# A four-layer selective-scan kernel: the product with C, the state sum and the gate move from VectorE and TensorE to GpSimd, and the scan's drive moves to PSUM

## The chip, the cores and the metric

The kernel runs on one core of one Trainium2 chip. Its engines are named here as the profile names them: PE (TensorE's matmuls; PEld its weight loads), DVE (VectorE), ACT (ScalarE), POOL (GpSimd) and SP (SyncE, which here only issues transfers). The metric is the device time of one launch in microseconds. A difference of 0.2% (about 10 us) is about what a measurement of this kernel can tell from no change.

## The reference

An input `x` of 64 images, 2048 channels and 24 by 12 pixels goes through four layers of the same form (with a group normalisation and a residual connection around each, which this change does not touch; one layer's core is shown). All is float32.

```python
xp  = x.reshape(B, C, 3, H // 3, 3, W // 3).mean(axis=(3, 5))       # 9 tokens an image
tok = layernorm(xp.reshape(B, C, 9).transpose(0, 2, 1) @ pe_w + pe_b) * ln_g + ln_b
xs, z = split(tok @ in_w)                        # 1536 channels each
xc  = silu(conv3(xs) + conv_b)
d_r, Bp, Cp = split(xc @ xproj_w)                # 48, 16 and 16 columns
delta = softplus(d_r @ dtproj_w + dtproj_b)
dA  = exp(delta[..., None] * A)                  # 16 states a channel
dBu = delta[..., None] * Bp[:, :, None, :] * xc[..., None]
s   = dA_i * s + dBu_i                           # over the 9 tokens
y   = sum over the states of s * C_i
y   = (y + xc * D_param) * silu(z)
out = resize_bilinear(y @ out_w)                 # 3x3 back to 24x12
```

## The kernel before

Three phases follow one another. The first (statistics) reads all of `x` and reduces each image to nine numbers a channel. The second (`layers`) runs the four layers on those numbers alone. The third (`apply`) reads `x` again, adds the interpolated result and writes the output.

In `layers` the 64 images are two halves of 32, with 288 tokens each (`TOK`). The work is cut into slots: one slot runs the recurrence of one half in one layer, and beside it the back part of the other half's previous recurrence (the `out` products and the residual sums) and the front part of that half's next one (normalisations, `pe`, `in`, convolution, `xp`, `dt`). There are eight slots with a recurrence, a start before them (front part alone) and an ending after them (back part alone). A slot has 48 steps (`STEPS`): 12 blocks of 128 channels (`m`) times 4 groups of 4 states (`q`). A step handles a tile of 128 by 1152 (4 states by 288 tokens).

One step on DVE: `drive` writes weights times B into a tile of `st` (L1090), the scan runs over it in place (L1102), the result is multiplied by C (L1106), and `halve` adds two of its four states to the other two (L1112). PE then adds the rest by multiplying with an identity and accumulating in `y_ps` (`state_sum`, L811, two matmuls of 288 columns a step). Once a block, DVE makes the weights `wt` (L1086) and `gated` applies D, `y_ps` and the gate (L1121, L1126); once in four blocks it turns the result into modes (nine instructions, L262 to L1135 or L1133). The last of these instructions raises `yhat_ready`, on which the next slot's `out` products wait.

Every engine has its own program in a fixed order, with semaphores between them. `BACK_STEP`, `PE_STEP`, `IN_STEP`, `Z_STEP` and `DT_STEP` say in which step PE makes which product; ACT and DVE take the parts of the other half in the steps that follow from these. PE's products go to four banks in turn (`mm_free`). Their weights go through a ring of two buffers (`wring`), loaded by SP in the order of use. GpSimd computes nothing: its queue issues the loads and stores of the residual (`lds`), of the pooled values (`ld`), and of B and C (`bc`). Two instructions of one engine of which the second needs the first have a semaphore wait between them (`o.link`).

Of the kernel before, what the change touches and what calls it, by code (L numbers as in the profile page):

```python
# [13 lines left out]
P = 128  # L14
# [22 lines left out]
NQ = 4  # L37
NS = STATE // NQ
NDA, NST = 2, 4
# [36 lines left out]
def constants():  # L76
# [21 lines left out]
    con[:, C_EN:C_EN + T] = e / n  # L98
# [12 lines left out]
BACK_STEP = [0, 1, 2, 4, 5, 6, 7, 9, 10, 11, 12, 13, 14, 15, 17, 18]  # L111
# [15 lines left out]
GATE_STEP = 2  # L127

assert all((m - NZ + 1) * NQ + GATE_STEP < n < (m + 1) * NQ + GATE_STEP - 2 for m, n in enumerate(Z_STEP))

# [6 lines left out]
class Plan:  # L137
# [4 lines left out]
    def __init__(self, back, here, front):  # L142
        self.steps = []
        for n in range(STEPS):
            todo = []
            if back:
# [8 lines left out]
            if here:  # L155
                todo += [("z", m) for m in on(n, Z_STEP)]
            self.steps.append(todo)
# [3 lines left out]
        self.chunk = {e: i for i, e in enumerate(self.chunks)}  # L161

# [323 lines left out]
def layers(nc, sb, ps, sem, con_d, vec_d, pe_d, in_d, xp_d, dt_d, out_d, pr_d, s_d, bc_d, cperp):  # L486
# [23 lines left out]
    wt = sb("wt", [P, TOK], F32)  # L510
# [22 lines left out]
    bc_full = [sem(f"bc_full{q}") for q in range(NQ)]  # L533
# [16 lines left out]
    dA_free = [sem(f"dA_free{q}") for q in range(NDA)]  # L550
    driven = sem("driven")
    sc_ready = sem("sc_ready")
    sc_used = [sem(f"sc_used{q}") for q in range(NST)]
    y_free = [sem(f"y_free{i}") for i in range(2)]
    yhat_ready = sem("yhat_ready")
    cgrp_sum = sem("cgrp_sum")
    pool_steps = sem("pool_steps")
# [4 lines left out]
    GROUPS = KI // MT  # L562

# [51 lines left out]
    with nc.Block() as block:  # L615
        @block.sync
        def _(sp):
            def finished(t, e):
# [5 lines left out]

            def run(t):
                plan = t.plan
                for n, e in enumerate(plan.chunks):
                    kind, i = e
                    if e == ("xp", 0):

                        if t.here is not None:
                            sp.wait_ge(mm_done, t.made("dt", KI - 1))
                        sp.dma_start(dtw[:], row(dt_d, t.front, 0)).then_inc(dtw_full, 16)

                    if n >= 2:
                        sp.wait_ge(*finished(t, plan.chunks[n - 2]))
                    elif plan is ENDING:
                        sp.wait_ge(mm_done, t.products + t.rounds - 2 * (1 - n))
                    elif plan is not FIRST:
                        sp.wait_ge(xp_done, 2 * t.s + n + 1)  # L640
# [3 lines left out]
                    sp.dma_start(wring[:, n % 2, 0:src.shape[1]], src).then_inc(w_full[n % 2], 16)  # L644
            each_slot(run, sp.Fori)

        @block.gpsimd
        def _(pool):
            pool.dma_start(con[:], con_d).then_inc(con_full, 16)

            def move(dst, src):

                pool.sem_inc(pool_steps, 1)
                return pool.dma_start(dst, src)

            def load_s(h, c):
                move(lds[:, c % 2, :], s_d[h, c]).then_inc(s_full[c % 2], 16)

            def load_pr(h, c):
                for a, buf in ((1, ldp[c % 2]), (0, ldr[c % 2])):  # L660
                    move(buf.rearrange("p (g n) -> p g n", n=PACK),
                         pr_d[h * HG:(h + 1) * HG, :, a, c * PACK:(c + 1) * PACK].rearrange("g p n -> p g n")
                         ).then_inc(pr_full[c % 2], 16)

            def state(t, s, h):

                front = t.front is not None
                if front:

                    if t.back is not None:  # L670
                        pool.wait_ge(yhat_ready, FREE + s - 1)
                    src = vec_d[t.front] if isinstance(t.front, int) else vec_d[bass.ds(t.front, 1)].rearrange("a p n -> (a p) n")
                    move(vec[:, h, :], src).then_inc(vec_full, 16)
                load_s(h, 0)
                load_s(h, 1)
                if front:

                    if t.here is not None:
                        pool.wait_ge(h_ready, s)
                    load_pr(h, 0)  # L680
                    load_pr(h, 1)
                for c in range(CHUNKS):
                    if t.back is not None:

                        for k, uses in enumerate(t.used("out", c * JC + JC - 1)):
                            pool.wait_ge(mm_free[k], FREE + uses)
                        move(s_d[h, c], lds[:, c % 2, :]).then_inc(s_stored[c % 2], 16)

                        pool.wait_ge(s_stored[c % 2], ((s - 2) * 2 + c // 2 + 1) * 16)
                    if front:  # L690

                        pool.wait_ge(r_sum, s * CHUNKS + c + 1)
                        pool.wait_ge(ge_done, s * CHUNKS + c + 1)
                    if c + 2 < CHUNKS:
                        load_s(h, c + 2)
                        if front:
                            load_pr(h, c + 2)

            def spread(s, h):

                pool.wait_ge(dbc_ready, s + 1)
                move(bc_d[h], dbc[RANK:DBC, :]).then_inc(bc_stored, 16)
                pool.wait_ge(bc_stored, (s + 1) * 16)
                for q in range(NQ):

                    if not isinstance(s, int) or s > 0:
                        pool.wait_ge(sc_ready, s * STEPS - NQ + q + 1)
                    for a in range(2):
                        r = slice(a * STATE + q * NS, a * STATE + (q + 1) * NS)
                        move(bc[:, r, :], bc_d[h, r, :].unsqueeze(0).broadcast_to([P, NS, TOK])).then_inc(bc_full[q], 16)  # L710

            def run(t):
                state(t, t.s + 1, 1 - t.h)
                if t.front is not None:
                    spread(t.s + 1, 1 - t.h)
# [3 lines left out]
        def _(pe):  # L719
            for q in range(NST):  # L720
                pe.sem_inc(sc_used[q], FREE)
# [58 lines left out]
            def norm_sums(s, h, n):  # L780
                for c in on(n, SUM_STEP):
# [3 lines left out]
                    for j in range(JC):  # L785
                        pe.matmul(gm_ps, blk, pv[:, :, j, :, 0], start=(c == 0 and j == 0),
                                  stop=(c == CHUNKS - 1 and j == JC - 1))
                    pe.wait_ge(r_sq, s * CHUNKS + c + 1)
                    rv = chunk4(ldr[c % 2])
                    for j in range(JC):  # L790
                        ins = pe.matmul(ge_ps, blk, rv[:, :, j, :], start=(c == 0 and j == 0),
                                        stop=(c == CHUNKS - 1 and j == JC - 1))
# [10 lines left out]
            def state_sum(s, n):  # L803

                m, q = n // NQ, n % NQ
                if q == 0:

# [580 lines left out]
```

## Time and profile before

| what | value |
|---|---|
| median of 3 runs | 4924.68 us (4922.99 to 4928.85) |
| the profiled execution, its own time | 4921.04 us |
| its span, first to last instruction | 4919.4 us |
| busy share of the span: DVE, PE, ACT, POOL | 85%, 71%, 30%, 3% |

An engine's busy share is a mean over the three phases, which have different limits. The stretches of the span, in microseconds from its start: statistics up to about 808, the start of the layers to 997, eight slots to 4075, the ending to 4178, and the third phase to the end. Busy PE is modelled by the profiler, and does not mean that PE is at its peak. In views of instructions, a row has the line, engine, operation, output and inputs with their shapes and the count, then the busy time and the mean of one in ns.

### The profile page before, as it was taken

How to read it: one execution, taken by the hardware profiler on the slowest of the kernel's cores; microseconds unless marked ns; L12 is line 12 of the kernel's file. 1: busy time of each engine (PE TensorE's matmuls, PEld its weight loads, DVE VectorE, ACT ScalarE, POOL GpSimd, SP SyncE). 2: the span in 40 equal slices, each digit the busy share in tenths (PEclk: the TensorE clock that was granted, in tenths of full speed). 3: DMA queues.
4: the chain of work that ended last, by engine and by line, in shares of the span. 5: the costliest groups of instructions: out<-in, count | busy, mean ns of one | idle time of the engine just before them, and what ended most of it. 6: DMA issues, size and time to landing. Idle time of an engine off the chain costs nothing. (4 is left out here: it accounts for less than half of the span.)

```text
span 4919.4 us, 43429 instructions
## 1 busy us (share of the span) xinstructions
PE 3513.3 (71%) x14146; PEld 2533.5 (51%) x14146; DVE 4173.4 (85%) x4316; ACT 1465.4 (30%) x2513; POOL 169.4 (3%) x271
## 2 busy tenths in 40 slices
PE   7677672757588778779769769868877738655554
PEld 6555562535466556557547547646655526322332
DVE  7999995289999999999999999999999991665554
ACT  5454450143333343333333343333333320000000
POOL 0000000010010010000000000001000000000000
PEclk9888886868899889989889889989988858555555
DMA  6545542231152143243234225215213203999999
GB/s 275 235 180 237 205 203 91 76 123 65 45 197 89 67 161 113 71 139 129 70 126 149 73 84 174 91 45 191 96 66 129 102 13 122 407 423 423 423 423 398
DMA packets 153597, 827.17 MB, mean 168 GB/s; under 512 B 12097, under 2 KB 14273, under 8 KB 139073
## 3 DMA queue, kind: packets, MB, share of 16 engines
q1 hardware_dynamic: 85136, 535.02, 28.8%
q0 software_dynamic: 34480, 138.89, 8.1%
q10 hardware_dynamic: 33792, 151.00, 7.4%
q8 instruction: 87, 1.43, 0.1%
q14 instruction: 102, 0.83, 0.1%
HBM read 640.54 MB, written 184.32 MB: 168 GB/s over the span
## 5 line engine op out<-in xcount | busy, mean ns | idle before, releaser
L1102 DVE TENSOR_TENSOR_SCAN st<-dA,st 128x1152 f32<-128x1152 f32 x384 | 979.2, 2550 | 6.7 <-ACT dA L911 3.8
L911 ACT ACTIVATE dA<-xy,neg_a 128x256 f32<-128x256 f32 x1536 | 649.5, 496 | 819.7 <-DVE st L1102 815.8
L732 PE MATMUL mm_ps<-us,wring 128*128 128x288 f32 x3072 | 789.4, 416 | 73.4 <-DVE us L1133 61.9
L732 PEld LDWEIGHTS mm_ps<-us,wring 128*128 128x128 f32 x3072 | 599.3, 196 | 251.3 <-issue 58.8
L732 PE MATMUL mm_ps<-hid,wring 128*128 128x288 f32 x2304 | 633.2, 434 | 127.9 <-ACT hid L879 57.1
L367 PE MATMUL sums<-xb,st_con 128*128 128x288 f32 x2048 | 535.5, 427 | 205.0 <-DMA xb<-x_dram 205.0
L811 PE MATMUL y_ps<-st,con 128*128 128x288 f32 x1536 | 493.1, 452 | 208.5 <-DVE st L1112 208.3
L732 PEld LDWEIGHTS mm_ps<-hid,wring 128*128 128x128 f32 x2304 | 466.0, 204 | 280.8 <-issue 81.2
L367 PEld LDWEIGHTS sums<-xb,st_con 128*128 128x128 f32 x2048 | 410.3, 201 | 329.8 <-issue 211.3
L1321 DVE TENSOR_TENSOR xa<-xa,acc 128x1152 f32<-128x1152 f32 x256 | 336.4, 1350 | 268.5 <-DMA xa<-x_dram 253.6
L1275 PE MATMUL acc<-ap_spread,turned 9*128 9x288 f32 x2048 | 323.5, 737 | 297.7 <-DVE xa L1321 273.3
L1090 DVE TENSOR_TENSOR st<-bc,wt 128x1152 f32<-128x1152 f32 x384 | 514.0, 1339 | 7.7 <-PE y_ps L811 2.8
L1106 DVE TENSOR_TENSOR st<-st,bc 128x1152 f32<-128x1152 f32 x384 | 518.7, 1351 | 0.3
L811 PEld LDWEIGHTS y_ps<-st,con 128*128 128x128 f32 x1536 | 313.1, 209 | 342.4 <-DVE st L1112 186.1
L732 PE MATMUL mm_ps<-xy,wring 128*128 128x288 f32 x1536 | 399.6, 421 | 92.6 <-DVE xy L1025 92.6
L732 PEld LDWEIGHTS mm_ps<-xy,wring 128*128 128x128 f32 x1536 | 303.6, 198 | 183.0 <-issue 73.6
L1275 PEld LDWEIGHTS acc<-ap_spread,turned 9*128 9x128 f32 x2048 | 127.9, 296 | 483.0 <-DVE xa L1321 450.9
L382 ACT ACTIVATE junk<-xb 128x2304 f32<-128x2304 f32 x128 | 271.6, 2122 | 164.2 <-DMA xb<-x_dram 157.6
L1112 DVE TENSOR_TENSOR st<-st 128x576 f32<-128x576 f32 x384 | 291.0, 758 | 13.2
L859 ACT ACTIVATE ld<-ld 128x1152 f32<-128x1152 f32 x32 | 37.2, 1163 | 404.2 <-DVE ld L1002 404.2
L984 DVE TENSOR_TENSOR lds<-lds,mm_ps 128x288 f32<-128x288 f32 x128 | 57.5, 449 | 110.0 <-PE mm_ps L732 108.3
L767 PE MATMUL ln_ps<-us,wring 128*80 128x288 f32 x192 | 67.4, 524 | 111.3 <-DVE us L1069 111.3
(158 smaller groups left out, 3072.7 us busy)
## 6 DMA issues: line engine op xcount, KB each, us to landing
xb<-x_dram SPq DMA_DIRECT2D x64, 2304.0 KB, 14.1
xa<-x_dram SPq DMA_DIRECT2D x64, 2304.0 KB, 49.1
out_dram<-xa ACTq DMA_DIRECT2D x64, 2304.0 KB, 35.2
wring<-outw_dram SPq DMA_DIRECT2D x128, 768.0 KB, 4.4
wring<-inp_dram SPq DMA_DIRECT2D x96, 768.0 KB, 4.4
wring<-pe_dram SPq DMA_DIRECT2D x48, 1024.0 KB, 4.8
ld<-pr_scratch POOLq DMA_DIRECT2D x64, 576.0 KB, 7.8
bc<-bc_scratch POOLq DMA_DIRECT2D x64, 576.0 KB, 8.5
```

What stands on the lines that cost most here:

```text
L367: ins = pe.matmul(sums[:, i % 2, c, 0:JC * 6 * W], con[:, C_ID:C_ID + P], v[:, c, :, k, :], start=(k == 0), stop=(k == 3))
L382: act.activation(junk[:, 0:half], xb[:, i, n * half:(n + 1) * half], ACT.Square, accum_out=sumsq[:, bass.ds(g * QB + i, 1), n:n + 1]).then ...
L732: ins = pe.matmul(mm_ps[:, k, 0:TOK], lhs(n), rhs(n), start=(n == 0), stop=(n == ksteps - 1))
L767: ins = pe.matmul(xp_ps[0:DBC, 0:TOK], w[:, n * DBC:(n + 1) * DBC], us[:, hf, m * TOK:(m + 1) * TOK], start=(m == 0), stop=(m == KI - 1))
L811: ins = pe.matmul(y_ps[:, m % 2, 0:TOK], ident, st[:, n % NST, t * TOK:(t + 1) * TOK], start=(q == 0 and t == 0), stop=(q == NQ - 1 and t ...
L911: ins = act.activation(v, d, func, bias=bias, scale=neg_a[:, h, a:a + 1])
L1090: dve.tensor_tensor(v, bc[:, q * NS:(q + 1) * NS, :], wt[:].unsqueeze(1).broadcast_to([P, NS, TOK]), ALU.mult).then_inc(driven, 1)
L1102: dve.tensor_tensor_scan(buf, dA[:, n % NDA, :], buf, 0.0, ALU.mult, ALU.add).then_inc(dA_free[n % NDA], 1)
L1106: o.done(dve.tensor_tensor(v, v, bc[:, STATE + q * NS:STATE + (q + 1) * NS, :], ALU.mult))
L1112: dve.tensor_tensor(v[:, 0:NS // 2], v[:, 0:NS // 2], v[:, NS // 2:NS], ALU.add).then_inc(sc_ready, 1)
L1275: ins = pe.matmul(acc[:, e, i, 0:PIX], turned[rows, k, j * P:(j + 1) * P], spread[rows, :], start=True, stop=True)
L1321: dve.tensor_tensor(v, v, acc[:, e, :, 0:PIX], ALU.add).then_inc(acc_read, 1)
```

## The change

DVE writes the drive of each step to a tile in PSUM (`drive_ps`, three banks) and scans from there into one of three `st` tiles instead of four. The weights `wt` are made for four blocks at once. Multiplying by C (`weigh`), adding the groups of states (`add`, into the new tile `yacc`), halving twice, adding the D term and gating (`gate`) are all done by GpSimd, eleven dependent instructions a block. ACT makes the D term in place (`skips`). The identity products on PE, `halve` and `gated` go. The mode transform is done three steps after a group of four blocks, for the last group in step 1 of the next slot, and its factor 0.5 is moved into a constant. All transfers that GpSimd's queue issued are issued by SP, between the weight loads. PE makes the `z` products first in their step, and all lists of steps are new: `out` starts in step 2 instead of 0, and `xp` comes in step 42 instead of 45. To free PSUM banks, `gm_ps` shares a bank with `ln_ps`.

```diff
-NDA, NST = 2, 4
+NDA, NST = 2, 3
...
-    con[:, C_EN:C_EN + T] = e / n
+    con[:, C_EN:C_EN + T] = 0.5 * e / n
...
-BACK_STEP = [0, 1, 2, 4, 5, 6, 7, 9, 10, 11, 12, 13, 14, 15, 17, 18]
+YHAT_STEP = 1
+MODES_STEP = 3
+SKIP_STEP = 1
+BACK_STEP = [2, 3, 4, 5, 6, 7, 8, 9, 11, 12, 13, 14, 16, 17, 18, 19]
...
-PE_STEP = [GN_STEP + n for n in (2, 3, 5, 6, 8, 9)]
+PE_STEP = [GN_STEP + n for n in (2, 3, 4, 6, 7, 8)]
...
-IN_STEP = [LN_STEP + n for n in (3, 4, 5, 5, 6, 8, 9, 10, 10, 11, 11, 12)]
+IN_STEP = [LN_STEP + n for n in (3, 3, 4, 4, 5, 6, 6, 7, 7, 8, 8, 9)]
...
-Z_STEP = [n for n in (3, 8, 16, GN_STEP + 1, GN_STEP + 7, LN_STEP + 7) for _ in range(2)]
+Z_STEP = [n for n in (0, 10, 15, GN_STEP, LN_STEP, LN_STEP + 2) for _ in range(2)]
...
-    wt = sb("wt", [P, TOK], F32)
+    yacc = sb("yacc", [P, NS * TOK], F32)
...
-    y_ps = ps("y_ps", [P, 2, 512], F32)
-    gm_ps = ps("gm_ps", [P, 512], F32)[:, 0:HB]
     ln_ps = ps("ln_ps", [P, 512], F32)
+    gm_ps = ln_ps[:, 512 - HB:512]
+    drive_ps = ps("drive_ps", [P, 3 * 512], F32)[:, 0:NS * TOK]
...
+            def store_s(t, s, h, c):
+                for k, uses in enumerate(t.used("out", c * JC + JC - 1)):
+                    after(mm_free[k], FREE + uses)
+                sp.dma_start(s_d[h, c], lds[:, c % 2, :]).then_inc(s_stored[c % 2], 16)
+            def load_next(t, s, h, c):
+                if t.back is not None:
+                    after(s_stored[c % 2], ((s - 2) * 2 + c // 2 + 1) * 16)
+                if t.front is not None:
+                    after(r_sum, s * CHUNKS + c + 1)
+                    after(ge_done, s * CHUNKS + c + 1)
+                if c + 2 < CHUNKS:
+                    load_s(h, c + 2)
+                    if t.front is not None:
+                        load_pr(h, c + 2)
...
+                    if n == 2 and t.here is not None:
+                        spread(t.s, t.h)
+                    if n == 2 and plan is not FIRST:
+                        load_first(t, s, h)
+                    if n >= 2:
+                        state_upto(t, s, h, plan.at[n - 2], done)
...
+            def weigh(s, n):
+                m, q = n // NQ, n % NQ
+                v = st[:, n % NST, :].rearrange("p (n t) -> p n t", t=TOK)
+                to = v if q else yacc[:].rearrange("p (n t) -> p n t", t=TOK)
+                if m == 0:
+                    pool.wait_ge(c_full[q], (s + 1) * 16)
+                pool.wait_ge(scanned, s * STEPS + n + 1)
+                pool.tensor_tensor(to, v, bc[:, STATE + q * NS:STATE + (q + 1) * NS, :], ALU.mult).then_inc(weighted, 1)
+            def add(s, n):
+                pool.wait_ge(weighted, s * STEPS + n + 1)
+                if n % NQ > 1:
+                    pool.wait_ge(added, adds(s, n - 1))
+                pool.tensor_tensor(yacc[:], yacc[:], st[:, n % NST, :], ALU.add).then_inc(added, 1)
+            def gate(t, m):
+                s, u = t.s, us[:, t.h, m * TOK:(m + 1) * TOK]
+                pool.wait_ge(added, adds(s, m * NQ + NQ - 1))
+                pool.tensor_tensor(yacc[:, 0:half], yacc[:, 0:half], yacc[:, half:2 * half], ALU.add).then_inc(y_halved, 1)
+                pool.wait_ge(y_halved, s * KI + m + 1)
+                pool.tensor_tensor(yacc[:, 0:TOK], yacc[:, 0:TOK], yacc[:, TOK:2 * TOK], ALU.add).then_inc(y_summed, 1)
+                pool.wait_ge(y_summed, s * KI + m + 1)
+                pool.wait_ge(skips, s * KI + m + 1)
+                pool.tensor_tensor(u, u, yacc[:, 0:TOK], ALU.add).then_inc(y_skipped, 1)
+                k, uses = t.bank("z", m)
+                pool.wait_ge(mm_free[k], FREE + uses + 1)
+                pool.wait_ge(y_skipped, s * KI + m + 1)
+                pool.tensor_tensor(u, u, zs[:, m % NZ, :], ALU.mult).then_inc(gated, 1)
...
+                    if here and n % NQ == SKIP_STEP:
+                        m = n // NQ
+                        u = us[:, t.h, m * TOK:(m + 1) * TOK]
+                        act.wait_ge(driven, t.s * STEPS + m // MT * MT * NQ + 1)
+                        act.activation(u, u, ACT.Identity, bias=0.0, scale=vec[:, t.h, V_D + m:V_D + m + 1]).then_inc(skips, 1)
...
+                    o.link(dve.tensor_tensor(wt, xy[:, h, some], us[:, h, some], ALU.mult))
...
+                if n > 0 or not isinstance(s, int) or s > 0:
+                    dve.wait_ge(scanned, s * STEPS + n)
+                w = wt[:, m % MT * TOK:(m % MT + 1) * TOK]
+                dve.tensor_tensor(drive_ps.rearrange("p (n t) -> p n t", t=TOK), bc[:, q * NS:(q + 1) * NS, :],
+                                  w.unsqueeze(1).broadcast_to([P, NS, TOK]), ALU.mult).then_inc(driven, 1)
...
             def recurrence(s, h, n):
+                drive(s, h, n)
+                dve.wait_ge(dA_ready, s * STEPS + n + 1)
+                if n >= NST or not isinstance(s, int) or s > 0:
+                    if (n - NST) % NQ == 0:
+                        dve.wait_ge(weighted, s * STEPS + n - NST + 1)
+                    else:
+                        dve.wait_ge(added, adds(s, n - NST))
                 dve.wait_ge(driven, s * STEPS + n + 1)
-                dve.tensor_tensor_scan(buf, dA[:, n % NDA, :], buf, 0.0, ALU.mult, ALU.add).then_inc(dA_free[n % NDA], 1)
-                if n + 1 < STEPS:
-                    drive(s, h, n + 1)
-                dve.wait_ge(dA_free[n % NDA], FREE + s * (STEPS // NDA) + n // NDA + 1)
-                o.done(dve.tensor_tensor(v, v, bc[:, STATE + q * NS:STATE + (q + 1) * NS, :], ALU.mult))
+                dve.tensor_tensor_scan(st[:, n % NST, :], dA[:, n % NDA, :], drive_ps, 0.0, ALU.mult, ALU.add).then_inc(scanned, 1)
+            def modes(s, h, g):
+                dve.wait_ge(gated, s * KI + (g + 1) * MT)
...
-                        halve(n)
-                        if n % NQ == GATE_STEP and n > NQ:
-                            gated(t, s, h, n // NQ - 1)
+                        if n % (MT * NQ) == MODES_STEP and n > MT * NQ:
+                            modes(s, h, n // (MT * NQ) - 1)
```

## Rows read from the trace of the kernel before

**Rows 1.** Busy time of each engine in three stretches: a slot, the last slot, the ending.

```profile
core 0: us, PE busy (x) PEld busy (x) DVE busy (x) ACT busy (x) POOL busy (x), PEclk, DMA share, GB/s
...
2148.00:2534.00 386.00, 304.85 (x1156) 229.57 (x1156) 363.49 (x346) 132.15 (x262) 16.29 (x25) 0.88 0.32 109
...
3690.00:4075.00 385.00, 241.80 (x804) 167.75 (x803) 368.09 (x326) 118.69 (x249) 10.05 (x19) 0.74 0.22 78
4075.00:4178.00 103.00, 94.60 (x384) 73.51 (x383) 7.26 (x16) 0.00 (x0) 3.20 (x6) 0.96 0.41 142
```

**Rows 2.** One line's instructions: durations min/median/max, first and last start.

```profile
L1133 DVE TENSOR_TENSOR us<-us,con x8: 1358/1359/1360, 1376.6 to 4073.2; 128x1152 f32<-128x1152 f32 x8
```

**Rows 3.** Groups of DVE instructions by line and shape, whole span.

```profile
L1102 DVE TENSOR_TENSOR_SCAN st<-dA,st 128x1152 f32<-128x1152 f32 x384 | 979.2, 2550 | 6.7 <-ACT dA L911 3.8 <-DVE us L1126 2.3
L1106 DVE TENSOR_TENSOR st<-st,bc 128x1152 f32<-128x1152 f32 x384 | 518.7, 1351 | 0.3
L1090 DVE TENSOR_TENSOR st<-bc,wt 128x1152 f32<-128x1152 f32 x384 | 514.0, 1339 | 7.7 <-PE y_ps L811 2.8
L1321 DVE TENSOR_TENSOR xa<-xa,acc 128x1152 f32<-128x1152 f32 x256 | 336.4, 1350 | 268.5 <-DMA xa<-x_dram 253.6 <-PE acc L1275 14.7
L1112 DVE TENSOR_TENSOR st<-st 128x576 f32<-128x576 f32 x384 | 291.0, 758 | 13.2
...
L1086 DVE TENSOR_TENSOR wt<-xy,us 128x288 f32<-128x288 f32 x96 | 41.7, 434 | 8.0 <-issue 5.6 <-DMA bc<-bc_scratch 2.4
```

**Rows 4.** DVE in order of time: start, duration, instruction; one slot's steps.

```profile
2192.53 2.55 DVE L1102 TENSOR_TENSOR_SCAN st<-dA,st 128x1152 f32<-128x1152 f32 x1
2195.00 1.33 DVE L1090 TENSOR_TENSOR st<-bc,wt 128x1152 f32<-128x1152 f32 x1
2196.25 1.35 DVE L1106 TENSOR_TENSOR st<-st,bc 128x1152 f32<-128x1152 f32 x1
2197.63 0.76 DVE L1112 TENSOR_TENSOR st<-st 128x576 f32<-128x576 f32 x1
2198.31 2.55 DVE L1102 TENSOR_TENSOR_SCAN st<-dA,st 128x1152 f32<-128x1152 f32 x1
...
2213.85 0.51 DVE L1121 SCALAR_TENSOR_TENSOR us<-us,vec,y_ps 128x288 f32<-128x288 f32 x1
2214.39 0.46 DVE L1126 SCALAR_TENSOR_TENSOR us<-us,zs 128x288 f32<-128x288 f32 x1
2214.97 0.46 DVE L984 TENSOR_TENSOR lds<-lds,mm_ps 128x288 f32<-128x288 f32 x1
```

**Rows 5.** Groups of DVE and PE instructions, one slot (2148 to 2534).

```profile
L1001 DVE TENSOR_TENSOR xy<-ld,lds 128x1152 f32<-128x1152 f32 x4 | 5.4, 1358 | 0.8 <-DVE lds L984 0.5
...
L1069 DVE SCALAR_TENSOR_TENSOR us<-xy,us 128x3456 f32<-128x3456 f32 x1 | 3.8, 3757 | 3.7 <-ACT xy L891 3.7
...
L262 DVE TENSOR_TENSOR xy<-us 128x384 f32<-128x384 f32 x3 | 2.1, 687 | 0.1
...
L262 DVE TENSOR_TENSOR us<-xy 128x384 f32<-128x384 f32 x3 | 1.7, 567 | 0.1
...
L811 PE MATMUL y_ps<-st,con 128*128 128x288 f32 x185 | 56.5, 434 | 10.5 <-DVE st L1112 10.5
```

**Rows 6.** PE in order of time: one `z` pair, one `out` product.

```profile
2293.47 5.98 PE L732 MATMUL mm_ps<-hid,wring 128*128 128x288 f32 x24
...
2300.26 5.98 PE L732 MATMUL mm_ps<-us,wring 128*128 128x288 f32 x24
```

**Rows 7.** DVE around the last scan of the last slot, in time order.

```profile
4060.03 2.56 DVE L1102 TENSOR_TENSOR_SCAN st<-dA,st 128x1152 f32<-128x1152 f32 x1
...
4068.20 0.69 DVE L262 TENSOR_TENSOR xy<-us 128x384 f32<-128x384 f32 x1
```

**Rows 8.** Transfers by line: count, KB each, median us from issue to landing.

```profile
wring<-outw_dram SPq DMA_DIRECT2D x128, 768.0 KB, 4.4
...
ld<-pr_scratch POOLq DMA_DIRECT2D x64, 576.0 KB, 7.8
```

More of the change, by code:

```diff
@@ L145, in __init__ @@
             todo = []
+            if here:
+                todo += [("z", m) for m in on(n, Z_STEP)]
             if back:
@@ L161, in __init__ @@
         self.chunk = {e: i for i, e in enumerate(self.chunks)}
+        self.at = [n for n, todo in enumerate(self.steps) for e in todo if e in self.chunk]
         assert len(self.chunks) % 2 == 0
@@ L532, in layers @@
     bc_stored = sem("bc_stored")
-    bc_full = [sem(f"bc_full{q}") for q in range(NQ)]
+    b_full = [sem(f"b_full{q}") for q in range(NQ)]
+    c_full = [sem(f"c_full{q}") for q in range(NQ)]
     mm_done = sem("mm_done")
@@ new lines, in load_first @@
+            def load_first(t, s, h):
+                load_s(h, 0)
+                load_s(h, 1)
+                if t.front is not None:
+                    if t.here is not None:
+                        after(h_ready, s)
+                    load_pr(h, 0)
+                    load_pr(h, 1)
+                    if t.back is not None:
+                        after(yhat_ready, FREE + s - 1)
+                    src = vec_d[t.front] if isinstance(t.front, int) else vec_d[bass.ds(t.front, 1)].rearrange("a p n -> (a p) n")
+                    sp.dma_start(vec[:, h, :], src).then_inc(vec_full, 16)
@@ new lines, in state_upto, with spread, states @@
+            def state_upto(t, s, h, step, done):
+                for c in range(CHUNKS):
+                    if ("store", c) not in done and step >= CHUNK_STEP[c]:
+                        done.add(("store", c))
+                        if t.back is not None:
+                            store_s(t, s, h, c)
+                    if ("next", c) not in done and step >= SUM_STEP[c]:
+                        done.add(("next", c))
+                        load_next(t, s, h, c)
+            def spread(s, h):
+                after(dbc_ready, s + 1)
+                sp.dma_start(bc_d[h], dbc[RANK:DBC, :]).then_inc(bc_stored, 16)
+                after(bc_stored, (s + 1) * 16)
+                again = not isinstance(s, int) or s > 0
+                def states(r, full):
+                    sp.dma_start(bc[:, r, :], bc_d[h, r, :].unsqueeze(0).broadcast_to([P, NS, TOK])).then_inc(full, 16)
+                for q in range(NQ + 1):
+                    if q < NQ:
+                        if again:
+                            after(driven, s * STEPS - NQ + q + 1)
+                        states(slice(q * NS, (q + 1) * NS), b_full[q])
+                    if q > 0:
+                        if again:
+                            after(weighted, s * STEPS - NQ + q)
+                        states(slice(STATE + (q - 1) * NS, STATE + q * NS), c_full[q - 1])
@@ L665, in state @@
[L665 to L710, printed above, removed]
@@ L716, in _ @@
+            def run(t):
+                if t.here is not None:
+                    for n in range(STEPS):
+                        weigh(t.s, n)
+                        if n % NQ:
+                            add(t.s, n)
+                        if n % NQ == NQ - 1:
+                            gate(t, n // NQ)
             each_slot(run, pool.Fori)
@@ L820, in run @@
                         project(t, e)
-                    if t.here is not None and n > 0:
-                        state_sum(t.s, n - 1)
-                if t.here is not None:
-                    state_sum(t.s, STEPS - 1)
             each_slot(run, pe.Fori)
```

144 lines of the change are left out of this document (52 added, 92 removed).

## The prediction

> **What bounds the kernel now.** I read the table of stretches first. In a slot of 386 us DVE is busy for 363 and PE for 305; in the last slot, which has no front part, DVE is busy for 368 of 385 while PE falls to 242, and the slot is no shorter [rows 1]. So DVE sets the slots, and the change touches almost nothing outside them. The length of a slot comes from the line that ends each recurrence: its eight instances start from 1376.6 to 4073.2 us, so seven periods of 385.2 us [rows 2]. Then the groups by line: four instructions a step, 384 of each, are most of DVE's time [rows 3]. Last the order of time: in a plain step one scan starts 5.78 us after the other (2192.53 to 2198.31), and nothing is idle between [rows 4]. Of 48 steps that is 277 us; the other 108 are the gates, the other half's work and some 20 us of waits.
>
> **DVE after the change.** The multiplication by C and the halving leave the step; drive and scan stay, but now each waits for the other. A dependent instruction starts 0.03 us after its forerunner's end (L1106 at 2196.25 lasts 1.35, L1112 starts 1.38 later), an independent one 0.08 before it (L1090 lasts 1.33, L1106 starts 1.25 later) [rows 4]. So drive and scan take 1.34 + 0.03 + 2.55 + 0.03 = 3.95 us [rows 3, 4] in place of 5.78: 48 x 1.83 = 88 us a slot. The two gate instructions go: 12 times 2213.85 to 2214.97, 1.12 us [rows 4], 13 us. Twelve `wt` of 0.434 (5.2 us) become three of 1152 columns at 1.36 (4.1) [rows 3, 5], 1 us. DVE falls by 102 to 283 us a slot, its present waits included. No row shows DVE writing to PSUM. The nearest is one that reads an operand of 1152 columns there: 1350 ns, beside 1351 with both in SBUF [rows 3]. I take nothing for it; if the write cost one more link of 0.13 a step, that would be 6 us a slot.
>
> **PE.** The identity products go: 56.5 of its busy 304.9 us [rows 1, 5]. The rest, 248, and its present idle 81 (386 - 305) [rows 1] make 329. A `z` pair takes 5.98 us [rows 6], and three of the six pairs now come where PE waits for normalisations, which fills 18 of the idle time: 312. That is a floor for the chain from one slot's modes over `out`, `pe`, `in` and `xp` to the next slot's step sizes. It leaves DVE at 283 unable to go below about 312. The D term on ACT is twelve short instructions a slot on an engine that is busy for 132 of 386 us [rows 1], and costs nothing.
>
> **SP's queue.** It takes over about 26 transfers a slot, in line with the weight loads. Twice a slot a weight load is queued behind two loads of 576 KB that land after 7.8 us; with its own 4.4 [rows 8] that is 12.2, against an `out` product of 5.98 us [rows 6] that PE works on meanwhile. PE waits 6.2 us twice, 12 us a slot, and the floor becomes 324. What hides it is a slot that something else makes longer. Stores and waits on `mm_free` also stand ahead of weight loads, but each waits for work that PE's order has nearly done by then. The loads of B and C are issued while four steps of the old slot remain.
>
> **GpSimd.** This is the term that decides. A block has seven instructions of 1152 columns (four `weigh`, three `add`), one of 576, three of 288, each waiting for the one before it. The trace shows no arithmetic on GpSimd. Below, DVE's prices bound it: 7 x 1.351 + 0.758 + 3 x 0.434 = 11.5 us a block [rows 3], 138 a slot. Above, the slowest instruction of that width, the scan at 2.55 us [rows 3], and shares of it by columns for the shorter ones: 7 x 2.55 + 1.28 + 3 x 0.64 = 21.0 us. I take the upper end: an engine of which no arithmetic is seen shouldn't be priced like the best one. For the dependence I add 11 times the 0.13 us by which dependent and independent starts differ on DVE [rows 4]: 22.5 us a block, 270 a slot. By itself GpSimd would be hidden under DVE's 283 and PE's 312.
>
> The Trainium skill, "GPSIMD Engine Reference", section 3.1, gives 4497 ns for a GpSimd add of two inputs over 2048 columns; an estimate from it is 2.53 us for 1152, and by it the slot's sum would be 268 instead of 270. No row here shows it.
>
> **What DVE and GpSimd cost each other.** Both will read SBUF most of the time, and no row shows them computing side by side. For each DVE instruction that reads two SBUF tensors the price lies between nothing and its whole duration. The scan reads one SBUF tensor and PSUM after the change. The drive reads two: 48 x 1.339 = 64 us a slot [rows 3]. The others with two SBUF inputs come to about 60: 21 of 1152 columns at 1.358, one of 3456 at 3.76, twelve modes each at 0.69 and 0.57 [rows 5], and some 12 us of normalisation by columns. I charge GpSimd with the drives and not with the rest. A drive comes in every step, directly ahead of the scan, when GpSimd has a finished tile to work on; the rest comes in runs in which DVE scans nothing and GpSimd, at most three tiles behind, soon has nothing to do. With 48 restarts of 0.13 (6 us) the slot is 270 + 64 + 6 = 340 us, set by GpSimd, above DVE's 283 and PE's 324.
>
> **The end.** After the last scan the modes now wait for GpSimd: a `weigh`, an `add` and the gate, 2.55 + 2.55 + 1.28 + 3 x 0.64 + 6 x 0.13 = 9.1 us, against 5.6 now (4062.59 to 4068.20 [rows 7]). GpSimd is two tiles behind by then, 10 us more. So 14 us once, ahead of the ending.
>
> **The sum.** 8 x (385.2 - 340) = 362 us less, 14 more: 4921 - 362 + 14 = 4573 us for the profiled execution, of which all but 1.6 us lie in its span. It is 3.6 below the median of the runs, so 4577.
>
> **Rivals.**
> *They don't hinder each other* (or GpSimd's arithmetic is nearer to DVE's price). Then PE's chain sets the slot: 312 us, 4921 - 586 + 4 + 4 = 4343, and with SP's 12 us a slot fully exposed 4439. For it: GpSimd's 270 fits under both. Against it: nothing in the trace, which has no such overlap.
>
> *They exclude each other wholly.* The place is every DVE instruction that reads two SBUF tensors: while GpSimd works, DVE waits for its end, and the other way round. The slot is then at least the sum 270 + 64 + 60 = 394 us, and the time 4921 + 70 + 14 + 4 = 5009: slower. With all 124 us exclusive, the point from which it decides is a GpSimd instruction of 2.46 us: (385 - 124 - 17 of restarts) / (12 x 8.25 instructions of full width). Or, at 2.55, when 115 of the 124 us exclude. For it: 2.55 is above 2.46, if barely, and a drive that waits 2.5 us for a GpSimd instruction holds back the scan, the evictions behind it in DVE's order, and so PE. Against it: it needs both the upper price and exclusion for every instruction.
>
> By the Trainium skill, "SBUF — State Buffer", section "Who interferes with whom", a DVE instruction with two SBUF inputs and a GpSimd instruction that reads SBUF are such a pair, and the second to issue is blocked for the whole of the first. By that rule the time would be this rival's 5009, not 4577. No run here shows it yet.
>
> *SP's queue sets the slot.* If every one of the four stops for a store and a load exposed a full 12.2 us, PE's floor would be 312 + 49 = 361, and the time 4921 - 194 + 14 + 4 = 4745. PE works ahead from two buffers, so I count it within the first forecast's range.
>
> **How the numbers follow.** Partial hindrance, the forecast, 0.40: between about 4450 and 4850 us, SP's queue as its bound included. No hindrance, 0.22: from 4330 to 4450. Full exclusion, 0.38: from 4850 to 5120, since its two terms are each at their upper bound and either may be a little less. Of this 0.38 I put 0.30 on slower by over 0.2% (about 10 us, what a measurement of this kernel can tell from no change), 0.05 on within 0.2%, 0.03 on faster. Faster in all: 0.40 + 0.22 + 0.03 = 0.65. The range 4330 to 5050 leaves out a little of the first and the upper part of the last, together under 0.2; the forecast's own range is 4450 to 4850.
>
> **What would show it.** Slots (from one `yhat_ready` instruction to the next) of 340 us; POOL busy over 80% of a slot, with rows of about 2.5 us at 1152 columns; DVE waiting before scans for POOL. Right for no hindrance: slots of 310 to 325, PE busiest, POOL waiting for scans. Right for exclusion: POOL rows or drives stretched well beyond 2.55 and 1.34 us, or DVE idle ahead of drives, and slots near 394. The forecast fails if a GpSimd instruction is not near 2.55 us, if the normalisation's runs collide too, or if the chain over PE has more waits than now.

## The result, and the profile after

The changed kernel is slower: 5155.7 us, median of 4 runs (5154.5 to 5158.19), beside 4923.84 us before. The ratio is 1.047, with an interval of 1.0452 to 1.0488. That is outside the predicted range of 4330 to 5050, and on the other side of no change.

I read the profile after in the order of the prediction. First the slots, by the line that ends each recurrence (duration least/median/most in ns, first and last start), and the stage of the eight slots with one slot of it as stretches (columns as in [rows 1]):

```profile
L1171 DVE TENSOR_TENSOR us<-us,con x8: 1358/1359/1361, 1413.6 to 4310.5; 128x1152 f32<-128x1152 f32 x8
```

```profile
992.00:4311.00 3319.00, 1938.93 (x7135) 1447.18 (x7133) 2994.93 (x1708) 1105.92 (x2225) 2560.81 (x1056) 0.77 0.29 96
2241.00:2655.00 414.00, 269.28 (x1000) 201.42 (x1000) 368.87 (x221) 140.77 (x283) 311.84 (x130) 0.81 0.31 101
```

Seven periods in 2896.9 us make a slot of 413.8 us, against 385.2 before [rows 2]. Eight times the 28.6 is 229 of the 232 us by which the medians differ; what lies outside the slots hardly moved. In the slot DVE is busy for 369 of 414 us with fewer instructions than before. GpSimd, which the prediction made the bound, is busy for 312 and stands still for the rest. PE is busy for 269, the identity products being gone. So DVE's time did not get shorter. Its groups by line say where (busy us, mean ns, idle before):

```profile
L1161 DVE TENSOR_TENSOR_SCAN st<-dA,drive_ps 128x1152 f32<-128x1152 f32 x384 | 980.7, 2554 | 82.3 <-ACT dA L965 29.4 <-POOL yacc L756 9.9 <-DVE drive_ps L1147 1.4
L1147 DVE TENSOR_TENSOR drive_ps<-bc,xy 128x1152 f32<-128x1152 f32 x384 | 925.1, 2409 | 6.3 <-DVE xy L1141 1.3
...
L1060 DVE TENSOR_TENSOR ld<-ld,lds 128x1152 f32<-128x1152 f32 x32 | 96.4, 3012 | 0.0
...
L266 DVE TENSOR_TENSOR xy<-us 128x384 f32<-128x384 f32 x24 | 67.4, 2810 | 0.0
...
L1042 DVE TENSOR_TENSOR lds<-lds,mm_ps 128x288 f32<-128x288 f32 x128 | 56.6, 442 | 178.9 <-PE mm_ps L802 178.9
```

The scan, which reads one tensor in SBUF and one in PSUM, lasts what it did [rows 3]. So does L1042, one operand in SBUF and one in PSUM. The drive, with two operands in SBUF, went from 1339 ns [rows 3] to 2409. Most other instructions with two SBUF operands went the same way, though the change did not touch them: L1060, the same 1152 columns, lasts 3012 ns, and L266, one of the modes' instructions of 384 columns (0.69 us in [rows 5]), lasts 2.81 us. None of this shows as idle time. A DVE instruction that is held up has a longer row, not a gap ahead of it.

What holds it up is seen in the two engines side by side, in order of time. DVE, then GpSimd (start, duration, instruction; in brackets idle time):

```profile
2300.15 3.78 DVE L1147 TENSOR_TENSOR drive_ps<-bc,xy 128x1152 f32<-128x1152 f32 x1
2304.06 2.55 DVE L1161 TENSOR_TENSOR_SCAN st<-dA,drive_ps 128x1152 f32<-128x1152 f32 x1
2306.53 0.43 DVE L1042 TENSOR_TENSOR lds<-lds,mm_ps 128x288 f32<-128x288 f32 x1
2306.88 3.66 DVE L1147 TENSOR_TENSOR drive_ps<-bc,xy 128x1152 f32<-128x1152 f32 x1
```

```profile
2298.98 3.73 POOL L756 TENSOR_TENSOR st<-st,bc 128x1152 f32<-128x1152 f32 x1
2302.87 3.53 POOL L763 TENSOR_TENSOR yacc<-yacc,st 128x1152 f32<-128x1152 f32 x1 [0.16 <-POOL st L756]
2306.70 2.61 POOL L756 TENSOR_TENSOR st<-st,bc 128x1152 f32<-128x1152 f32 x1 [0.30 <-DVE st L1161]
2309.47 3.54 POOL L763 TENSOR_TENSOR yacc<-yacc,st 128x1152 f32<-128x1152 f32 x1 [0.16 <-POOL st L756]
```

The first drive starts while GpSimd's `weigh` runs. GpSimd ends at 2302.71 and the drive at 2303.93, 1.22 later, about a drive's own time. The `add` starts within the drive and ends at 2306.40, 2.47 after it. Here the two take strict turns, and whoever comes second pays. The scan runs through beside the `add`, and the eviction L1042 beside the next `weigh`.

By the Trainium skill, "SBUF — State Buffer", section "Who interferes with whom", a DVE instruction with two SBUF inputs and a GpSimd instruction that reads SBUF contend, and whichever issues first keeps the shared ports for its whole length. The trace agrees, with the ends 1.22 and 2.47 us apart, down to the scan that is left alone at 2554 ns. This was the recorded rival of full exclusion. Its 5009 us is nearer than the forecast's 4577, though the measured time lies above its own 4850 to 5120 as well.

GpSimd's own price is read from the least durations, those that met nothing (tile `yacc`, least/median/most in ns):

```profile
L763 POOL TENSOR_TENSOR yacc<-yacc,st x288: 2607/2857/3797, 1004.5 to 4298.7; 128x1152 f32<-128x1152 f32 x144
...
L769 POOL TENSOR_TENSOR yacc<-yacc x96: 1397/1706/2407, 1020.0 to 4301.4; 128x576 f32<-128x576 f32 x96
L771 POOL TENSOR_TENSOR yacc<-yacc x96: 790/1118/1934, 1022.4 to 4302.9; 128x288 f32<-128x288 f32 x96
```

A block is 7 x 2.61 + 1.40 + 3 x 0.79 = 22.0 us, and twelve are 264 a slot. Its groups by line hold the rest, the idle time at the end of each row:

```profile
L756 POOL TENSOR_TENSOR st<-st,bc 128x1152 f32<-128x1152 f32 x288 | 926.0, 3215 | 471.3 <-DVE st L1161 471.3
L763 POOL TENSOR_TENSOR yacc<-yacc,st 128x1152 f32<-128x1152 f32 x288 | 881.2, 3060 | 35.1 <-POOL st L756 23.8
L756 POOL TENSOR_TENSOR yacc<-st,bc 128x1152 f32<-128x1152 f32 x96 | 266.5, 2776 | 412.1 <-DVE st L1161 401.5 <-issue 10.6
```

GpSimd's busy time in the stage is 2560.8 / 8 = 320 us a slot, so it spends 56 waiting its turn for DVE. It stands idle for scans 471.3 + 401.5 us; 206.6 of that is the one wait ahead of the first slot, so 666 / 8 = 83 us a slot. The short gaps ahead of its other instructions are 71 us in all, 9 a slot. 264 + 56 + 83 + 9 = 412 is the slot of 414 us to within 2. So GpSimd is not the bound of a slot either, though it comes near in the last one, which has no front part: there it is busy for 368 of 414 us.

### The profile page after: what moved, and what is told of

Same layout as the page of the kernel before. It is cut to its first block and busy times, and to the rows that moved or that the text cites. A ratio compares the mean times of both kernels' runs of the same rounds, so it can differ in the third digit from the quotient of the medians.

```text
span 5152.5 us, 40861 instructions
## 1 busy us (share of the span) xinstructions
PE 3122.8 (61%) x12610; PEld 2250.7 (44%) x12610; DVE 4236.1 (82%) x3284; ACT 1503.5 (29%) x2609; POOL 2591.4 (50%) x1110
## 5 line engine op out<-in xcount | busy, mean ns | idle before, releaser
L756 POOL TENSOR_TENSOR st<-st,bc 128x1152 f32<-128x1152 f32 x288 | 926.0, 3215 | 471.3 <-DVE st L1161 471.3
L1161 DVE TENSOR_TENSOR_SCAN st<-dA,drive_ps 128x1152 f32<-128x1152 f32 x384 | 980.7, 2554 | 82.3 <-ACT dA L965 29.4
L1147 DVE TENSOR_TENSOR drive_ps<-bc,xy 128x1152 f32<-128x1152 f32 x384 | 925.1, 2409 | 6.3 <-DVE xy L1141 1.3
L763 POOL TENSOR_TENSOR yacc<-yacc,st 128x1152 f32<-128x1152 f32 x288 | 881.2, 3060 | 35.1 <-POOL st L756 23.8
L802 PE MATMUL mm_ps<-hid,wring 128*128 128x288 f32 x2304 | 610.5, 426 | 146.5 <-DVE zs L1186 114.6
L756 POOL TENSOR_TENSOR yacc<-st,bc 128x1152 f32<-128x1152 f32 x96 | 266.5, 2776 | 412.1 <-DVE st L1161 401.5
L1259 POOL DMA_DIRECT2D modes<-s_scratch x16 | 12.0, 753 | 549.5 <-DVE points L1338 549.5
L1042 DVE TENSOR_TENSOR lds<-lds,mm_ps 128x288 f32<-128x288 f32 x128 | 56.6, 442 | 178.9 <-PE mm_ps L802 178.9
L802 PE MATMUL mm_ps<-dbc,dtw 48*128 48x288 f32 x192 | 72.5, 504 | 200.0 <-DVE lds L1042 173.1
```

What stands on the lines that cost most here:

```text
L756: pool.tensor_tensor(to, v, bc[:, STATE + q * NS:STATE + (q + 1) * NS, :], ALU.mult).then_inc(weighted, 1)
L763: pool.tensor_tensor(yacc[:], yacc[:], st[:, n % NST, :], ALU.add).then_inc(added, 1)
L802: ins = pe.matmul(mm_ps[:, k, 0:TOK], lhs(n), rhs(n), start=(n == 0), stop=(n == ksteps - 1))
L1042: dve.tensor_tensor(v, v, mm_ps[:, k, 0:TOK].rearrange("p (g n) -> p g n", g=HG), ALU.add).then_inc(mm_free[k], 1)
L1147: dve.tensor_tensor(drive_ps.rearrange("p (n t) -> p n t", t=TOK), bc[:, q * NS:(q + 1) * NS, :], w.unsqueeze(1).broadcast_to([P, NS, TOK] ...
L1161: dve.tensor_tensor_scan(st[:, n % NST, :], dA[:, n % NDA, :], drive_ps, 0.0, ALU.mult, ALU.add).then_inc(scanned, 1)
```

## The experiments

**GpSimd with almost nothing to do.** Every GpSimd instruction keeps its place and its waits, and works on 8 columns (the `weigh` is shown; `add` and the four instructions of the gate are cut likewise). Nearly all of the product with C, the sum over states and the gate is left out.

```
-pool.tensor_tensor(to, v, bc[:, STATE + q * NS:STATE + (q + 1) * NS, :], ALU.mult).then_inc(weighted, 1)
+pool.tensor_tensor(to[:, 0, 0:8], v[:, 0, 0:8], bc[:, STATE + q * NS, 0:8], ALU.mult).then_inc(weighted, 1)
...
```

> All GpSimd instructions work on 8 columns instead of 1152, 576 or 288; the output leaves out nearly all of the product with C, the state sum and the gate. Theory (GpSimd and every DVE instruction with two SBUF inputs exclude each other): with nothing to wait for, drives are back at 1.35 us instead of 2.41, and the slot falls from 414 to PE's chain, 312 to 330 us: 4350 to 4500 us. Rival 1 (the new queue on SP and the new order of steps slow the slots): the slot stays above 385 us, the time above 4920. Rival 2 (DVE's writes to PSUM and the two new waits a step are the loss): drives stay longer than 1.5 us.

The time is 4420.71 us, a ratio to before of 0.8975 (0.896 to 0.8989), with slots of (3577.1 - 1308.5) / 7 = 324.1 us. Stage and groups:

```profile
992.00:3578.00 2586.00, 1872.33 (x7132) 1410.54 (x7132) 2109.44 (x1707) 1107.38 (x2224) 458.44 (x1056) 0.85 0.37 123
```

```profile
L1147 DVE TENSOR_TENSOR drive_ps<-bc,xy 128x1152 f32<-128x1152 f32 x384 | 522.9, 1362 | 6.3 <-DVE xy L1141 1.3
...
L1060 DVE TENSOR_TENSOR ld<-ld,lds 128x1152 f32<-128x1152 f32 x32 | 43.3, 1352 | 0.0
```

The rows of DVE are back at their own lengths, the drive into PSUM among them (1362 beside 1339). So neither the new order of PE nor SP's queue nor the write to PSUM slows the kernel; GpSimd's work does, by 5156 - 4421 = 735 us. The two stages give the account: DVE's busy time differs by 2994.9 - 2109.4 = 885 us, of which the drives are 925.1 - 522.9 = 402 and everything else 483. DVE's idle time is 153 us less after than here (324 against 477), which leaves the 733 us by which the stages differ. Of the 483, instructions of 1152 columns have 183 and the modes 176. The groups with at most one operand in SBUF differ by about 1 us or less each, two `tensor_scalar` rows aside (last section). PE's granted clock differs too, 0.77 in the stage after and 0.85 here, but PE's busy time only by 67 us.

**The drive back in SBUF.** The drive goes into the `st` tile and the scan works in place; the wait for a free tile moves ahead of the drive with it.

```
-dve.tensor_tensor(drive_ps.rearrange("p (n t) -> p n t", t=TOK), bc[:, q * NS:(q + 1) * NS, :],
+dve.tensor_tensor(st[:, n % NST, :].rearrange("p (n t) -> p n t", t=TOK), bc[:, q * NS:(q + 1) * NS, :],
...
-dve.tensor_tensor_scan(st[:, n % NST, :], dA[:, n % NDA, :], drive_ps, 0.0, ALU.mult, ALU.add).then_inc(scanned, 1)
+dve.tensor_tensor_scan(st[:, n % NST, :], dA[:, n % NDA, :], st[:, n % NST, :], 0.0, ALU.mult, ALU.add).then_inc(scanned, 1)
```

> The drive is written into the st tile in SBUF and scanned in place, as before the change; everything else as in the changed kernel. Theory (exclusion by two SBUF inputs): 48 scans a slot become instructions with two SBUF inputs, so 48 x 2.55 = 122 us more a slot exclude GpSimd: slots near 520 us, the time 5900 to 6100, scans stretched from 2.55 to about 4 us. Rival (what stretches the drive is its write to PSUM, or GpSimd slows any DVE instruction): the scan stays at 2.55 us and the time within 2% of 5156.

The time is 5707.15 us, a ratio of 1.1587 (1.1568 to 1.1606), with slots of (4864.4 - 1495.5) / 7 = 481.3 us. Both are less than expected (at least 5900, near 520). The scan now has two SBUF operands, and waits too:

```profile
L1161 DVE TENSOR_TENSOR_SCAN st<-dA,st 128x1152 f32<-128x1152 f32 x384 | 1440.9, 3752 | 49.5 <-ACT dA L965 9.3 <-DVE st L1153 1.8
L1153 DVE TENSOR_TENSOR st<-bc,xy 128x1152 f32<-128x1152 f32 x384 | 980.0, 2552 | 93.9 <-POOL yacc L756 82.1 <-DVE xy L1141 1.9 <-DVE st L1161 1.2
```

The same scan takes 2554 ns from PSUM and 3752 from SBUF. So the PSUM part of the change is worth 551 us of the time, the moved wait included (drives stand 82 us for a free tile, where scans stood 10), and the number of SBUF operands decides who waits.

**The weights in PSUM.** The weighted input of a block is written behind the drive, in free columns of its PSUM banks, so that the drive reads one operand from SBUF. Twelve writes of 288 columns take the place of three of 1152, and ACT's D term, which overwrites their input, waits for each block's own write.

```
+    wt_ps = drive_all[:, NS * TOK:(NS + 1) * TOK]
...
-                    o.link(dve.tensor_tensor(wt, xy[:, h, some], us[:, h, some], ALU.mult))
...
+                if q == 0:
...
+                    o.link(dve.tensor_tensor(wt_ps, xy[:, h, tile], us[:, h, tile], ALU.mult))
...
-                                  w.unsqueeze(1).broadcast_to([P, NS, TOK]), ALU.mult).then_inc(driven, 1)
+                                  wt_ps.unsqueeze(1).broadcast_to([P, NS, TOK]), ALU.mult).then_inc(driven, 1)
```

> The weights of a block are written to the free columns of the drive's PSUM banks (12 instructions of 288 columns a slot instead of 3 of 1152), so that the drive reads one SBUF tensor and PSUM. Theory (exclusion by two SBUF inputs): drives are 1.35 us again and hold nobody; the 64 us a slot leave the exclusive sum of 277 + 124, and slots come to 345 to 365 us: 4600 to 4760 us, faster than before the change. Rival 1 (GpSimd's work slows every DVE instruction, or the drive's PSUM write does): drives stay near 2.4 us and the time near 5156. Rival 2 (the other two-input work and PE's chain set the slot anyway): drives are 1.35 us but the time is above 4900.

The time is 4883.81 us, a ratio of 0.992 (0.9904 to 0.9937), with slots of 380.4 us. The mechanism shows in full, the size does not:

```profile
L1148 DVE TENSOR_TENSOR drive_ps<-bc,drive_ps 128x1152 f32<-128x1152 f32 x384 | 521.3, 1357 | 7.0
L1147 DVE TENSOR_TENSOR drive_ps<-xy,us 128x288 f32<-128x288 f32 x96 | 129.6, 1350 | 4.3 <-DVE xy L1051 2.2 <-issue 1.1
...
L266 DVE TENSOR_TENSOR xy<-us 128x384 f32<-128x384 f32 x24 | 67.4, 2810 | 0.0
```

No drive waits any more: 404 us off DVE's rows. The twelve small writes wait instead (1350 ns each; the shortest, unhindered, takes 451), 129.6 us in all against 65.5 for the three large ones. The time fell by 272 us, to between the theory's 4600 to 4760 and the second rival's 4900. The rest of the two-operand work waits as before, so the kernel ends up about 40 us faster than the one before the change, and no more.

**Shorter GpSimd instructions.** The changed kernel with each `weigh` and `add` cut into two of 576 columns, so that whoever waits, waits for half (the `add` is shown; `weigh` is cut likewise, and the counts that wait on both are doubled).

```
-                pool.tensor_tensor(yacc[:], yacc[:], st[:, n % NST, :], ALU.add).then_inc(added, 1)
+                for k in range(2):
+                    r = slice(k * half, (k + 1) * half)
+                    pool.tensor_tensor(yacc[:, r], yacc[:, r], st[:, n % NST, r], ALU.add).then_inc(added, 1)
...
```

> The changed kernel, but each GpSimd instruction of 1152 columns is cut into two of 576 with nothing between them (84 more instructions a slot, 2 x 1.40 us for 2.61 by the rows of 576 columns, so 16 us more GpSimd work a slot). Theory H (a DVE instruction with two SBUF inputs waits out the rest of the GpSimd instruction that it meets; these waits, 90 us a slot, are the loss, and GpSimd itself has idle time): the rest is half as long, drives fall from 2.41 to about 1.9 us, slots from 414 to 370 to 385: 4800 to 4920 us. Rival S (the sum of all exclusive work sets the slot): GpSimd's added work makes it longer, 430 us: 5280.

The time is 5056.27 us, a ratio of 1.0268 (1.0253 to 1.0284), with slots of 400.4 us. The direction is that of waiting for the rest of an instruction, the size less than half of what was expected (13 us a slot):

```profile
L1165 DVE TENSOR_TENSOR_SCAN st<-dA,drive_ps 128x1152 f32<-128x1152 f32 x384 | 980.6, 2554 | 197.2 <-POOL yacc L767 69.8 <-POOL yacc L758 56.4 <-ACT dA L969 36.3
L1151 DVE TENSOR_TENSOR drive_ps<-bc,xy 128x1152 f32<-128x1152 f32 x384 | 745.4, 1941 | 6.3 <-DVE xy L1145 1.3
```

The drives give back 180 us, but DVE's scans now wait 126 us for GpSimd to free a tile, where they waited 10, and its modes wait 69 us for GpSimd's gate, where they waited 17. GpSimd becomes late: its busy time in the stage grows from 2561 to 2827 us. Some 115 us of that is its own price, 84 pairs a slot of 2 x 1.39 us (least durations) in place of 2.61; the rest is longer waits.

**Both, and a fourth tile.** The weights in PSUM together with the split; the weights in PSUM with a fourth `st` tile, in the part of `xy` that the weights left; and all three.

```
+    def tile_of(h, n):
+        return st3[:, n % NST, :] if n % NST < 3 else xy[:, h, KI * TOK:(KI + MT) * TOK]
```

> Weights in PSUM, as in the run before, and GpSimd's wide instructions cut in two. Theory H: of the 56 us a slot above the floor (380 - 324), 20 to 30 go: slots 350 to 360, 4640 to 4730 us. Rival S: 16 us a slot slower than with the weights in PSUM alone: 5010 us.

> Weights in PSUM, and a fourth st tile (in the part of xy that held the weights), so that GpSimd can be three tiles behind the scan instead of two. Theory T (GpSimd runs out of tiles while DVE does other work, and DVE then meets it again and again): slots 8 to 15 us shorter than with the weights in PSUM alone, 4760 to 4820 us. Theory H alone (waits are met wherever GpSimd works, and GpSimd is not the bound): within 0.5% of 4884.

> Weights in PSUM, GpSimd's wide instructions cut in two, and four st tiles. Theory H: as the run with weights and cut, 4640 to 4730 us. With theory T as well: 50 to 100 us less than that.

Weights and split take 4824.4 us, a ratio of 0.9797 (0.9784 to 0.9811). Weights and fourth tile take 4882.53, 0.9916 (0.9901 to 0.9932), which is the weights alone. All three take 4823.84, 0.9795 (0.9782 to 0.9809), which is the first two. So with the weights in PSUM, a theory that the slot is held by too few state tiles falls. On top of the weights the split gains 59 us, about a third of what I expected.

**GpSimd held still while DVE does other work.** To weights and split is added that GpSimd starts no tile while DVE makes modes (first kernel), nor while it works towards `pn_ready`, `tok_points` and `u_ready` (second). Nothing is computed otherwise; GpSimd waits. The lines under `t.front` are the second kernel's.

```
+    moded = sem("moded")
...
+                        if n == 0 and (not isinstance(t.s, int) or t.s > 0):
+                            pool.wait_ge(yhat_ready, FREE + t.s)
+                        if n % (MT * NQ) == MODES_STEP and n > MT * NQ:
+                            pool.wait_ge(moded, t.s * (GROUPS - 1) + n // (MT * NQ))
...
+                        if t.front is not None:
+                            for when, there in ((GN_STEP + 1, pn_ready), (LN_STEP, tok_points), (TANH_STEP, u_ready)):
+                                if n == when:
+                                    pool.wait_ge(there, t.s + 2)
                         weigh(t.s, n)
...
-                    o.done(dve.tensor_tensor(images(uv), images(uv), en, ALU.mult))
+                    dve.tensor_tensor(images(uv), images(uv), en, ALU.mult).then_inc(moded, 1)
+                    dve.wait_ge(moded, s * (GROUPS - 1) + g + 1)
```

> Weights in PSUM and cut GpSimd instructions (the best so far, 4824 us), and GpSimd starts no tile while DVE transforms to modes: it waits for the transform's last instruction, three times a slot, about 6.4 us each. Nothing else is moved. Theory H (each two-input DVE instruction waits out the GpSimd instruction that it meets, and GpSimd has time to spare): the 24 mode instructions a slot, now 317 us in all against 153 without GpSimd's work, fall back to near 153; if all of that is on the path, 4824 - 164 = 4660 us; 4660 to 4750 expected. Rival G (GpSimd is the bound by now): 3 x 6.4 x 8 = 154 us more of its standing still come on top, 4900 us or above.

> As the run before, and GpSimd also starts no tile in three runs of two-input DVE work of the other half: group normalisation up to pn_ready, layer normalisation up to tok_points, and the activation of the convolution up to u_ready. Theory H: up to 88 us less than the run before (rows of these instructions now, less those without GpSimd's work), 4590 to 4700 us. Rival G: slower than the run before.

With the pause for the modes the time is 4718.29 us, a ratio of 0.9581 (0.9568 to 0.9594), with slots of 359.4. With all four pauses it is 4641.89 us, 0.9426 (0.9413 to 0.9439), with slots of 349.8. Both times lie within what was expected. The modes' row in the first, and the stage and two of GpSimd's waits (us in total, times, longest) in the second:

```profile
L266 DVE TENSOR_TENSOR xy<-us 128x384 f32<-128x384 f32 x24 | 28.7, 1195 | 0.0
```

```profile
990.00:3800.00 2810.00, 1907.73 (x7145) 1431.08 (x7143) 2299.13 (x1781) 1109.19 (x2228) 2325.49 (x1728) 0.82 0.35 113
```

```profile
POOL st L761 <- DVE us L1187: 83.0, 16, 6.4
POOL st L761 <- DVE xy L1098: 79.5, 7, 11.9
```

The modes' row falls from the 1750 ns of weights and split to 1195, not quite to its own 0.69 us. Waits put on the engine with time to spare take 182 us off the whole. DVE's busy time in the stage is 2299 us, not 2995, with the same sums and products on GpSimd. This version beats the kernel before the change by 281 us, and the changed one by 514. What GpSimd's presence still costs is roughly 221 us (4642 - 4421; the first experiment keeps the weights in SBUF).

## Why the prediction was wrong

The step that failed is this one: "I charge GpSimd with the drives and not with the rest". Two things in it were wrong.

*The rest collides too.* I priced the other instructions with two SBUF operands at no hindrance, because they come in runs in which DVE scans nothing, and GpSimd "soon has nothing to do". The account of the first experiment puts 483 us on them, 60 a slot, more than the 402 of the drives. The modes show why. DVE in order of time, then GpSimd:

```profile
4081.60 3.12 DVE L265 TENSOR_TENSOR xy<-us 128x384 f32<-128x384 f32 x1
4084.63 3.11 DVE L266 TENSOR_TENSOR xy<-us 128x384 f32<-128x384 f32 x1
4087.77 2.98 DVE L268 SCALAR_TENSOR_TENSOR xy<-us,xy 128x384 f32<-128x384 f32 x1
```

```profile
4081.55 2.63 POOL L763 TENSOR_TENSOR yacc<-yacc,st 128x1152 f32<-128x1152 f32 x1
4084.13 3.06 POOL L756 TENSOR_TENSOR st<-st,bc 128x1152 f32<-128x1152 f32 x1
4087.28 2.94 POOL L763 TENSOR_TENSOR yacc<-yacc,st 128x1152 f32<-128x1152 f32 x1
```

One or two tiles behind is enough: each tile is two long instructions, and a short one of DVE waits for a whole long one, 0.69 us of work in 3.1. The run itself is stretched by the backlog, and lets GpSimd catch up at DVE's cost. The price of a collision is set by the length of the other engine's instruction, so the short ones are hurt most for their length. I had weighed them by their own: a price "between nothing and its whole duration" was no upper bound.

*The loss lands on DVE.* I put the drives on GpSimd's account, as if it gave way and DVE lost nothing. The two take turns, and in sum DVE waits 885 us and GpSimd some 56 x 8 = 448. GpSimd catches up while DVE scans; DVE, whose next scan, evictions and normalisations feed PE and GpSimd alike, does not. So the slot is set neither by GpSimd's sum, 340, nor by its work plus all excluded DVE work, the rival's 394, but, as I read it, by DVE's chain with its waits: DVE's rows fill 369 of 414 us. No run separates that chain from PE's, which it feeds and waits for. The rival named its 394 us a lower bound. The 20 us above it go with GpSimd standing idle for late scans, 83 us a slot, beside a DVE that it has made late. Weights in PSUM, split and pauses each take away or shorten collisions without taking away work, and the time follows: 5156, 4884, 4824, 4718, 4642.

The other terms held in number, two of them by luck.

- GpSimd's price was predicted at 2.55 us for 1152 columns and 270 us a slot; measured are 2.61, and 264 + 9 of restarts. The 2.55 was DVE's scan, borrowed as an upper bound for an engine with no row, so that it came so near is luck. The 0.13 us added for each link is 0.11 by the rows cited for it (0.03 after the end, 0.08 before it), 3 us a slot.
- The write to PSUM was predicted to cost nothing; it is 1362 beside 1339 ns, 9 us in the whole run.
- PE's chain was to be a floor of 312 to 324 us a slot, and the first experiment, where GpSimd is out of the way, has 324.1. But the 12 us of SP's queue in that 324 are not there: in its whole stage PE waits 1.2 us and PEld 2.9 us for weights from memory. That the rest was PE's chain, and not DVE's own waits on the same loop, was not told apart.
- The end was predicted to cost 14 us. The modes start 17.3 us after the last scan's end, where it was 5.6 [rows 7], so 12 us:

```profile
4285.64 2.55 DVE L1161 TENSOR_TENSOR_SCAN st<-dA,drive_ps 128x1152 f32<-128x1152 f32 x1 [3.30 <-POOL yacc L756]
4305.49 0.69 DVE L265 TENSOR_TENSOR xy<-us 128x384 f32<-128x384 f32 x1 [17.30 <-POOL us L778]
```

The condition that I gave for full exclusion, GpSimd instructions above 2.46 us, was met at 2.61, and one of the three listed ways to fail ("if the normalisation's runs collide too") is what happened. By the Trainium skill's rule, cited beside that rival, the sign came out right: slower, as measured (5156 us). The 0.38 that I gave the rival, with no row against it, was little.

The weights and the split gave between a quarter and two thirds of what I expected. A part of what is missing is seen as idle time of DVE in the stage. With the weights in PSUM DVE's busy time falls by 388 us, 64 more on the small writes included, and its idle time rises from 324 to 444, of which 89 are waits of its evictions (L1042 and L1089 in the changed kernel) for PE. With the split alone busy time falls by 284 and idle time rises to 510, of which 116 are waits for tiles and 51 waits of the modes for the gate. The rest, and which chain then holds the slot, is not settled.

## What to carry to other kernels

Before elementwise work goes to GpSimd beside a busy DVE, count the DVE instructions with two operands in SBUF, all of them and not only those in the moved step, and charge DVE for each with the rest of the GpSimd instruction that it can meet. Then take collisions away rather than work: one operand in PSUM (272 us here), shorter GpSimd instructions (59 us on top), and a wait that holds GpSimd still during runs of short DVE instructions (182 us). Held-up instructions show as long rows with a wide spread of durations, not as idle time, so compare means with the least duration in the row.

## What of the hardware was not expected

Instructions with one input were held up too: the broadcast of `rexp` by a `tensor_scalar`, from `small`, 288 columns, and a `tensor_scalar` of 32 columns without a broadcast (L1071). The first row of each is the changed kernel, the second the first experiment, with GpSimd on 8 columns:

```profile
L1079 DVE TENSOR_SCALAR rexp<-small x8: 310/2588/2591, 838.0 to 3728.0; 128x288 f32<-128x288 f32 x8
```

```profile
L1079 DVE TENSOR_SCALAR rexp<-small x8: 309/309/310, 837.2 to 3144.5; 128x288 f32<-128x288 f32 x8
```

```profile
L1071 DVE TENSOR_SCALAR small<-small 128x32 f32<-128x32 f32 x7 | 8.2, 1175 | 0.2
```

```profile
L1071 DVE TENSOR_SCALAR small<-small 128x32 f32<-128x32 f32 x7 | 1.3, 181 | 0.2
```

The same section of the Trainium skill counts `tensor_scalar` among the operations that can take the shared ports in a two-port mode; that these two ran in such a mode no run here shows.

A GpSimd instruction has a price apart from its columns, about 0.19 us. Unhindered, it takes 0.20 us for 8 columns (median of the `add` in the first experiment, 202 ns; the mean of 330 holds waits for DVE), then 0.79, 1.40 and 2.61 us at 288, 576 and 1152, about 2.1 ns a column.
